# Sorting the routed tokens in two passes, with a first item table made within the attention

## The diff under test

Quads 0 to 4 and quads 5 to 7 are sorted apart: there are 32 groups (two passes of 16 experts), each with its region in `routed`. A first table, for turn 0 alone, is made in the last steps of the attention from the choices of quads 0 to 4; a second, for all other turns, is made within turn 0, from those of all quads. There are now at most 64 + 31 = 95 items, run as 96 in 6 turns. Three shared halves (not seven) are done ahead of the items, two in each of the turns 1 to 4, one in turn 5, and four (not five) behind the items. Results of quads 0 to 4 are loaded back when the first 40 blocks are stored, and the last additions and stores are spread otherwise.

```diff
+PASSES = 2
+GROUPS = PASSES * EXPERTS
+QPASS = 5
-REGION = TOKENS + P
+REGION = QPASS * QTOK + P
...
-MAX_ITEMS = BLOCKS + EXPERTS - 1
+BPASS = QPASS * QUAD * TOP_K
+MAX_ITEMS = BLOCKS + GROUPS - 1
...
-AHEAD = 7
-PIECES = TURNS - 1
+AHEAD = 3
+PAIRED = 4
+PIECES = PAIRED + TURNS - 1
...
-DUE = {3: (0,), 2: (1,), 1: (2, 3)}
+DUE = {4: (0, 1), 3: (2,), 2: (3,), 1: (4,)}
+PE_TABLE, DVE_TABLE = (0, 2, 4, 8), (1, 3, 5, 9)
...
+        slots_of = {2: [{"gate": 0, "silu": 2, "up": 4, "product": 6, "down": 8, "add": 10},
+                        {"gate": 9, "silu": 11, "up": 12, "product": 14, "down": 15, "add": 15}],
+                    1: [{"gate": 1, "silu": 3, "up": 5, "product": 8, "down": 10, "add": 13}], 0: []}
...
@@ SP
-            sp.wait_ge(scat[1], 16 * QUAD * TOP_K * (NQ // 2 - 1))
+            sp.wait_ge(scat[0], 16 * QUAD * TOP_K * QPASS)
+            sp.wait_ge(t_pads[0], 16 * EXPERTS)
             sp.wait_ge(t_table, 2)
-            at = values(sp, table[0:1, T_ROW, 0:FIRST], EXPERTS * REGION)
+            at = values(sp, table_0[0:1, T_ROW, 0:BODY], GROUPS * REGION)
+            for j in range(BODY):
                 sp.dma_start(XS[:, j, :], routed[bass.ds(at[j], P), :]).then_inc(xs[j], 16)
...
+            pads(1)
+            sp.wait_ge(t_table, 3)
+            load(1, rows(1))
+            sp.wait_ge(scat[1], 16 * QUAD * TOP_K * (NQ - QPASS))
+            sp.wait_ge(t_pads[1], 16 * EXPERTS)
+            with sp.Fori(2, TURNS) as it:
                 load(it, rows(it))
+            for s_ in ysc[0]:
+                sp.wait_ge(s_, 16 * BPASS // 4)
+            for q in range(QPASS):
+                results_of(q)
+            for s_ in ysc[1]:
+                sp.wait_ge(s_, 16 * (BLOCKS - BPASS) // 4)
...
@@ DVE
+                if s == QPASS + 3:
+                    table_counts(pZ, 0)
+                if s == QPASS + 4:
+                    table_items(pZ, 0)
...
+                if s == QPASS + 3:
+                    table_ends(pZ, 0)
+                if s == QPASS + 4:
+                    table_rows(pZ, 0)
+                if last:
                     norm2(s - 2)
...
-            dve.wait_ge(t_cnt, 1)
...
-            for i in range(2, AHEAD - 1):
+            for i in range(AHEAD):
                 shared_h(i)
+            for i in range(AHEAD):
                 shared_add(i)
+            dve.wait_ge(t_table, 2)
             dve.wait_ge(t_zero, 32)
...
+                    if first and j in DVE_TABLE:
+                        (table_counts, table_ends, table_items, table_rows)[DVE_TABLE.index(j)](pAT, 1)
...
-            body(0, True)
-            with dve.Fori(1, TURNS) as it:
-                body(it, False)
+            body(0, True, 0)
+            dve.wait_ge(t_table, 3)
+            with dve.Fori(1, PAIRED + 1) as it:
+                body(it, False, 2)
+            with dve.Fori(PAIRED + 1, TURNS) as it:
+                body(it, False, 1)
...
@@ PE
+                if s == QPASS + 3:
+                    table_counts(pZ, 0)
+                if s == QPASS + 4:
+                    table_items(pZ, 0)
...
                     shared_gu(2)
                     hold(pAT, 10)
+                    table_rows(pZ, 0)
                 if last:
                     z_t(s - 2)
...
             hold(pAT, 4)
-            pe.wait_ge(c_cha, NQ)
+            for i in range(AHEAD):
+                shared_d(i, i)
             pe.wait_ge(c_slot, NQ)
...
             pe.wait_ge(t_table, 2)
-            body(0, True)
+            body(0, True, 0)
+            pe.wait_ge(t_table, 3)
...
```

More of the change, by code:

```diff
@@ L56 @@
 C_BASE = C_IOTA + EXPERTS
-C_SLOT = C_BASE + EXPERTS
+C_SLOT = C_BASE + GROUPS
 C_CUM = C_SLOT + 1
[L59 to L63, removed]
+C_STRICT = C_CUM + GROUPS
+C_ONE = C_STRICT + GROUPS
+C_BLOCK = C_ONE + GROUPS
+C_NEXT = C_BLOCK + BLOCKS
+C_ALL = C_NEXT + GROUPS
 W_Q, W_KV, W_O, W_R = 0, D, 3 * D, 4 * D
@@ L163, in preln_block @@
         pad = sb("pad", [P, PAD_ROWS, ROW])
[L164 to L175, removed]
+        pad_at = sb("pad_at", [1, GROUPS], I32)
+        cnt_e = sb("cnt_e", [GROUPS, P])
+        ends_a = sb("ends_a", [GROUPS, 2, P], I32)
+        ends_b = sb("ends_b", [GROUPS, 2, P], I32)
+        top_b = sb("top_b", [GROUPS, P])
+        split = sb("split", [GROUPS, P])
+        before = sb("before", [P, GROUPS])
+        before_v = sb("before_v", [P, 2, GROUPS])
+        before_w = sb("before_w", [P, GROUPS])
         item = sb("item", [P, 3])
@@ L327, in _, with pads @@
             sp.dma_start(Y[:, BLOCKS * YROW:], pad[:, 0, :]).then_inc(t_zero, 16)
[L330 to L333, removed]
+            sp.wait_ge(t_still, 16 * (GROUPS + 1))
+            def pads(p):
+                sp.wait_ge(t_pad, 2 + p)
+                for at in values(sp, pad_at[0:1, p * EXPERTS:(p + 1) * EXPERTS], GROUPS * REGION):
+                    sp.dma_start(routed[bass.ds(at, P), :], pad[:, 0, :]).then_inc(t_pads[p], 16)
+            pads(0)
             def rows(it):
-                return values(sp, table[0:1, T_ROW, bass.ds(it * BODY, BODY)], EXPERTS * REGION)
+                return values(sp, table[0:1, T_ROW, bass.ds(it * BODY, BODY)], GROUPS * REGION)
             def load(it, at):
@@ L511, in _, with body @@
                 shared(i)
[L512 to L519, removed]
+            def body(it, first, pieces):
                 for j in range(BODY):
@@ L524, in body @@
                         silu(n - 1, (j - 1) % BODY)
[L525 to L529, removed]
-            body(0, True)
-            with act.Fori(1, TURNS) as it:
-                body(it, False)
+                    for k, at in pieces_of(it, pieces):
+                        if j == at["silu"]:
+                            act.wait_ge(h_gu, k + (AHEAD + 1))
+                            act.wait_ge(h_h, k + AHEAD)
+                            nc.scalar.activation(sh_s[0][:, 0:2 * WIDE], piece[:, 0:2 * WIDE], ACT.Silu).then_inc(h_silu, 1)
+            body(0, True, 0)
+            with act.Fori(1, PAIRED + 1) as it:
+                body(it, False, 2)
+            with act.Fori(PAIRED + 1, TURNS) as it:
+                body(it, False, 1)
             for k in range(3):
@@ L537, in _, with store @@
                     silu(ITEMS - 1, BODY - 1)
+            def store(q):
+                act.wait_ge(c_out, q + 1)
+                act.dma_start(out_v[q], quad(X1, q).rearrange("p (b f) -> p b f", b=SPQ)).then_inc(s_out, 16)
             for i in range(AFTER, HALVES):
                 shared(i)
-            for q in range(WHOLE):
-                act.wait_ge(c_out, q + 1)
-                act.dma_start(out_v[q], quad(X1, q).rearrange("p (b f) -> p b f", b=SPQ)).then_inc(s_out, 16)
+                for q in DUE.get(HALVES - i + 1, ()):
+                    store(q)
+            for q in range(DUE[1][0], WHOLE):
+                store(q)
             for i in range(2 * WHOLE, HALVES):
@@ L725, in newton, with table_counts, table_ends @@
                 shift1(q)
+            def table_counts(bank, phase):
+                dve.wait_ge(t_cnt, phase + 1)
+                of = slice(phase * EXPERTS, (phase + 1) * EXPERTS)
+                nc.vector.tensor_tensor(pad_at[0:1, of], bank[0:1, 256 + of.start:256 + of.stop],
+                                        CN[0:1, C_BASE + of.start:C_BASE + of.stop], ALU.add).then_inc(t_pad, 1)
+                nc.vector.tensor_copy(cnt_e[:, :], bank[0:GROUPS, 0:P]).then_inc(t_cnts, 1)
+            def table_ends(bank, phase):
+                dve.wait_ge(t_end, phase + 1)
+                end = bank[0:GROUPS, P:2 * P]
+                nc.vector.tensor_scalar(ends_a[:, 0, :], end, float(P - 1), None, ALU.add)
+                nc.vector.tensor_copy(ends_a[:, 1, :], end).then_inc(t_int, 1)
+                dve.wait_ge(t_int, phase + 1)
+                nc.vector.tensor_single_scalar(ends_b[:, :, :], ends_a[:, :, :], 7, ALU.arith_shift_right).then_inc(t_shift, 1)
+                dve.wait_ge(t_shift, phase + 1)
+                nc.vector.tensor_copy(top_b[:, :], ends_b[:, 0, :])
+                nc.vector.tensor_tensor(split[:, :], ends_b[:, 0, :], ends_b[:, 1, :], ALU.subtract).then_inc(t_split, 1)
@@ new lines, in table_items @@
+            def table_items(bank, phase):
+                dve.wait_ge(t_cum, phase + 1)
+                slot_id = CN[:, C_SLOT:C_SLOT + 1]
+                nc.vector.tensor_scalar(before[:, :], bank[:, 0:GROUPS], slot_id, None, ALU.is_le).then_inc(t_v, 1)
+                dve.wait_ge(t_v, phase * 8 + 1)
+                nc.vector.tensor_tensor(before_v[:, :, :], before[:, :].unsqueeze(1).to_broadcast([P, 2, GROUPS]),
+                                        bank[:, GROUPS:3 * GROUPS].rearrange("p (a e) -> p a e", a=2), ALU.mult).then_inc(t_v, 1)
+                nc.vector.tensor_reduce(item[:, 0:1], before[:, :], AX.X, ALU.add).then_inc(t_v, 1)
+                dve.wait_ge(t_v, phase * 8 + 3)
```

(146 more changed lines are left out.)

163 lines of the change are left out of this document (65 added, 98 removed).

## The program it belongs to

```
x = x + attention(layernorm(x))          # elu(q)+1 and elu(k)+1 as features, 16 heads of 8
z = layernorm(x)
top_vals, top_idx = top_k(z @ router_w.T, 2)         # 16 experts
gates = sigmoid(top_vals)
moe = sum over the two experts e of gate_e * ((silu(z @ gate_e_w) * (z @ up_e_w)) @ down_e_w)
shared = (silu(z @ sg.T) * (z @ su.T)) @ sd.T        # 256 hidden features
out = x + moe + shared
```

## The kernel as it stood

| what | before |
|---|---|
| median of 3 runs | 315.88 us (312.81 to 319.72) |
| the profiled execution's own time | 313.22 us |
| its span in the trace | 311.4 us |
| PE busy | 237.6 us, 76% |
| DVE busy | 163.3 us, 52% |
| ACT busy | 126.5 us, 41% |
| POOL busy | 123.3 us, 40% |
| mean granted clock of PE | 0.909 |

### Profiler output for the unedited kernel

The page is one execution under the profiler, slowest core; times in us unless marked ns, Lnnn a source line. Parts: engine busy times, 40 slices in busy tenths (PEclk is TensorE's granted clock), DMA queues, the critical chain, the costliest instruction groups (busy, mean ns, idle before and its releaser), DMA issues.

```text
span 311.4 us, 5386 instructions
## 1 busy us (share of the span) xinstructions
PE 237.6 (76%) x1334; PEld 187.2 (60%) x1335; DVE 163.3 (52%) x759; ACT 126.5 (41%) x341; POOL 123.3 (40%) x132
## 2 busy tenths in 40 slices
PE   6999984859486868667998787788777869785960
PEld 2567763647365656435687676666566757674850
DVE  4768975364737553524444454543453434442496
ACT  2778772646361612140025444344254434341210
POOL 0000073717272737275401464645634534745000
PEclk9999996879687969796799999999999989995996
DMA  7999930101010101013924333322322323111795
GB/s 247 435 222 230 305 110 26 53 17 53 18 51 17 58 23 52 17 57 92 118 53 88 84 97 92 81 75 76 103 58 70 83 68 83 44 34 36 254 385 178
DMA packets 26842, 33.06 MB, mean 106 GB/s; under 512 B 4531, under 2 KB 21046, under 8 KB 26694
## 3 DMA queue, kind: packets, MB, share of 16 engines
q1 hardware_dynamic: 18934, 21.16, 24.4%
q0 software_dynamic: 4096, 8.46, 8.7%
q10 hardware_dynamic: 3792, 3.21, 4.2%
HBM read 15.74 MB, written 12.75 MB: 91 GB/s over the span
## 4 chain that ended last, share of the span: by engine, by line
PE 66%; issue 17%; DVE 8%; ACT 5%; another core or an unknown queue 3%; DVEq 1%; ACTq 0%
PE pQ L1189 7%; PE pZ L1189 6%; PE pKVN L1045 6%; PE pKVN L1197 4%; PE pZ L989 3%; PE pKVN L1005 3%; PE pN L1005 3%; PE pN L1197 3%; PE pN L1096 3%; PE pN L1183 3%; PE pKV L1015 3%; PE pN L1061 2%; PE pKV L1035 2%; PE pKVN L1204 2%
## 5 line engine op out<-in xcount | busy, mean ns | idle before, releaser
L383 POOL DMA_INDIRECT routed<-ZB,ROWS x64 | 61.6, 963 | 90.5 <-DVE ROWS L711 73.5
L400 POOL DMA_INDIRECT results<-Y x64 | 61.4, 960 | 73.8 <-DVE Y L843 55.3
L1189 PE MATMUL pQ<-WF,attT 128*128 x80 | 26.1, 409 | 7.1 <-issue 4.0
L838 DVE SCALAR_TENSOR_TENSOR Y<-pN,XS,Y 128x128 f32 x40 | 14.0, 351 | 33.1 <-PE pKVN L1197 13.5
L838 DVE SCALAR_TENSOR_TENSOR Y<-pKVN,XS,Y 128x128 f32 x40 | 14.0, 350 | 31.5 <-PE pN L1197 11.3
L1189 PE MATMUL pZ<-WF,attT 128*128 x80 | 26.1, 409 | 4.0 <-issue 3.7
L498 ACT COPY attT<-pT 128x256 f32<-128x256 f32 (+1 forms) x42 | 15.2, 363 | 31.3 <-PE pT L1183 10.5
L498 ACT COPY attT<-pN 128x256 f32<-128x256 f32 (+1 forms) x41 | 15.1, 367 | 21.0 <-PE pN L1183 8.6
L1045 PE MATMUL pKVN<-WA,XNT 128*128 128x256 f32 x64 | 22.2, 508 | 0.0
L1105 PE MATMUL pZ<-chosen,tri 128*128 128x64 bf16 x8 | 1.6, 200 | 24.6 <-issue 24.2
L1045 PEld LDWEIGHTS pKVN<-WA,XNT 128*128 128x128 f32 x64 | 15.9, 259 | 3.4 <-ACT XNT L441 0.5
(11 more groups left out here) (192 smaller groups left out, 567.6 us busy)
## 6 DMA issues: line engine op xcount, KB each, us to landing
XS<-routed SPq DMA_DIRECT2D x80, 65.0 KB
Y<-pad SPq DMA_DIRECT2D x1, 4160.0 KB
WF<-w_ffn SPq DMA_DIRECT2D x1, 3456.0 KB, 14.7
ZB<-results SPq DMA_DIRECT2D x6, 512.0 KB, 6.0
X<-x SPq DMA_DIRECT2D x8, 256.0 KB, 5.5
routed<-pad SPq DMA_DIRECT2D x25, 65.0 KB, 13.1
out<-X ACTq DMA_DIRECT2D x6, 256.0 KB, 2.4
routed<-ZB,ROWS POOLq DMA_INDIRECT x64
```

The lines of the kernel that those rows point to most:

```text
L383: nc.gpsimd.indirect_dma_start(routed, bass.IndirectOffsetOnAxis(ap=ROWS[:, q, t, k:k + 1], axis=0), Z[:, q, t, k, :], None).then_inc(scat ...
L400: nc.gpsimd.indirect_dma_start(results, bass.IndirectOffsetOnAxis(ap=Y[:, b * YROW + D:b * YROW + D + 1].bitcast(U32), axis=0), Y[:, b * Y ...
L838: nc.vector.scalar_tensor_tensor(part, pY[j % 2], XS[:, j, D + 1:D + 2], part, ALU.mult, ALU.add).then_inc(s_y, 1)
L1189: nc.tensor.matmul(pGU[j % 2][:, 0:2 * EXP_DIM], xhT[:, j % 2, 0, :], WF[:, bass.ds(w, 2 * EXP_DIM)], start=True, stop=True).then_inc(s_gu, 1)
```

## Forecast, written ahead of the run

Bound after the attention by PE's order of work and its handshakes with DVE and ACT; -16 + 3 - 6 + 24 + 12 + 4 = +21 us, leaned to +17, giving 333 us, 320 to 344 eight times in ten.

## Timing with the edit

Slower: a run takes 1.6% more time than it did.

The changed kernel takes 322.35 us (median of 10 runs, 317.43 to 325.54) against 315.99 us before (median of 10 runs, 312.81 to 319.72). Some runs of each kernel fell in a slower state; over the fast runs alone the means are 320.2 and 315.1 us, a ratio of 1.0162 with a 95% interval of 1.0095 to 1.023. It is slower, by 1.6%, where 333 us was forecast; whether by more than 2% the interval does not decide. The profiled execution took 320.02 us with a span of 318.2 us (311.4 before).

A forecast was written before the change was run, and what follows sets the result against it.

The forecast's parts named there:

- earlier start: Between the last rows and the first item's transposes: gap of 23.3 us falls to an estimated 7 us, 16 us less.
- The step that failed: From the attention's end onwards: POOL's stores and the loads keep up, while PE's order of work and handshakes bind.
- attention: First table in the attention's last two steps holds back the last quad's second normalisation; charged 3 us.
- end: Tail, 25.7 us before: one half fewer, additions and stores spread under the other four; some 6 us shorter.
- extra turn: Ninety-six items run instead of 80, one more turn at 24.6 us from first item to first item: 24 us added.
- second pieces: Four turns get a second piece, about 3 us of PE each, partly filling idle time, partly stalling: 12 us added.
- second table: Its DVE chain, 6.5 us before, now sits among items that keep DVE busy: 4 us added.
- leaned to 17 us: Whole kernel: +17 instead of the summed +21 us, because turns lose time to waits that a second piece may fill.
- The way to 308 us: Strongest opposing case: second pieces free, extra turn only 14 to 15 us of PE work, gap closed nearly; about 308 us.

## Review

### Why the prediction was wrong: the direction held, the size did not

**What decided the outcome.** The items (blocks of 128 rows of one expert) run in turns, loop bodies of 16 items each; a piece is a half of the shared expert that is done within a turn. The changed kernel is 1.6% slower, 6.8 us between the two traces, because 39 us of added work among the items is offset by three savings: 15 us from an earlier start (17.5 us gained, 2.4 us lost in the attention), 4 us at the end, and 13 us that the forecast did not know of. These 13 us are stalls under GpSimd's stores. With all 64 stores of finished blocks moved behind the items, the stretch from the first item to the first shared half behind the items takes 91.8 us in the kernel before and 130.8 us in the changed one: +39.0 us of work. With the stores in place it takes 120.8 and 146.6 us. So the stores cost 29.0 us before and 15.9 us after. The span follows but for rounding: -15.1 + 39.0 - 13.1 - 3.9 is the +6.8 us between the two traces, 318.2 against 311.4 us.

**The step that failed.** The forecast took it that GpSimd's stores and the loads keep up with the items, so that the stores cost nothing; with that it read the price of a turn, 24 us, as if it were work. Its sum was -16 (earlier start) + 3 (attention) - 6 (end) + 24 (extra turn) + 12 (second pieces) + 4 (second table) = +21 us, and the 13.1 us of store stalls that went are nearly all of the way from there to +6.8. A store takes GpSimd 0.96 us and 0.30 us to the next, 1.26 us. The reference's choices of experts make 79 items with rows for 64 stores, so 1.26 x 64 / 79 = 1.02 us of GpSimd for an item, while a turn without stores runs at 18.7 / 16 = 1.17 us for an item. That leaves GpSimd little room, so a small delay is enough to make its stores follow each other without a pause (this much is argued from the two figures, not tried). In such rows, mostly about the third or fourth store, ACT and DVE stop for some 2 us at waits for PE whose work was over. The turn of 24.6 us that was taken for the forecast held 5.9 us more than the 18.7 us of a turn without stores.

**Why the change thinned them.** Sorting in two passes leaves more blocks that several groups share: 94 items with rows for the same 64 stores, and items made longer by a second piece. What each of the two gives was not tried apart. The stores come in pairs with pauses, and turns 2 to 4 take 22.3, 21.8 and 20.6 us with two pieces, less than the 23.3, 24.6 and 24.3 us of turns 1 to 3 with one piece before. That the spacing does it, more than the number, is shown from both sides: with the stores of the changed kernel let go in fours, the same 10 to 12 in a turn, these turns took 26.2, 28.9 and 25.2 us and the kernel 337.45 us instead of 322.35; with the stores of the kernel before held to spaced pairs, turns 1 to 3 took 20.1, 20.0 and 22.3 us.

**Point by point.**
- The earlier start, forecast as 16 us gained and 3 us lost in the attention, measured as 17.5 and 2.4 us: right, as far as single traces go. In four traces of kernels that are as before up to there the first item starts at 162.1 to 168.9 us, in four that are as changed at 149.8 to 154.0 us, so these terms hold to some us only.
- The extra turn, forecast at 24 us: added alone to the kernel before, it cost 19.4 us. Too high, for the reason above.
- The second pieces, forecast at 3 us each: 2.2 us a turn without stores. With one piece instead of two in the changed kernel, its turns 2 to 4 gave only 1 us in 64.7 us back, and in turn 3 four stores ran in a row again (from 241.6 to 246.4 us); with the four halves moved to the end the kernel took 327.93 us, 5.6 us more.
- The second table within turn 0, forecast at 4 us: turn 0 grew by 6.7 us, and by 10.7 us (14.5 to 25.3) when no results are stored beside the items of either kernel, since before it lost 3 us to eight stores. This term was too small. Its largest single gap is one of PE, 2.7 us at 151.4 us, which waited while ACT stood idle for 3.2 us beside the last quad's eight stores; before, these ran beside the shared halves. After that stretch of waiting the granted clock was 0.50, the lower level of 1.2 GHz, from 154.0 to about 164 us: a pair of matmuls that takes 0.60 us at the higher level took 1.06 us. PE was busy for 9.9 us of these 10, so up to some 5 us of the turn are the clock's, as an estimate. The shares of the table and the stores were not priced apart. The lines of the timeline:

```profile
151.11 0.27 PE L1260 MATMUL pT<-CN,XS 128*128 128x128 f32 x1
...
152.68 0.95 POOL L403 DMA_INDIRECT routed<-ZB,ROWS  x1 [0.30 <-issue]
...
153.66 0.27 ACT L515 COPY attT<-pN 128x128 f32<-128x128 f32 x1 [3.23 <-remote]
...
154.06 1.22 PE L1269 MATMUL pZ<-WF,attT 128*128 x2 [2.68 <-issue]
```

- The end, forecast at 6 us less: 3.9 us less.
- By chance the forecast's three terms for the items, 24 + 12 + 4 = 40 us, come to the 39.0 us that the work costs without stores, with a turn too dear and turn 0 too cheap in it: the 39.0 us are 18.7 us for the extra turn, 8.6 us for the second pieces, 10.7 us in turn 0 and 0.9 us in the last turn with the drain. The forecast was wrong by what it left out. It leaned to 17 us in the hope that second pieces fill idle time; the idle time did go, but because the stores moved apart.
- The way to 308 us that the forecast named, with second pieces that cost nothing and an extra turn at 14 to 15 us, did not come: the pieces cost 2.2 us each and the extra turn 18.7 to 19.4 us.
- Turn 1 of the changed kernel, 32.4 us, was not long for want of code or of the table: without stores beside it, it took 20.4 us. Eight stores, which wait for the second table, ran in a row from 169.9 to 179.7 us, over the end of turn 0 and the start of turn 1. So some 12 of the 15.9 us that the stores still cost fell in this one turn.

**What stays open** is the path by which a store of GpSimd holds up a wait of ACT and DVE for PE. The runs show that it goes with stores in a row, and the timelines that in several such rows both engines resume within 0.2 us of each other. The Trainium skill, "SBUF — State Buffer", section "SBUF: two separate sides", says that a DMA cannot be slowed by a compute operation nor the other way round, and that only DVE and GpSimd share ports, while PE and ACT never wait on anyone there. The traces do not contradict it on ports, but they show that it doesn't settle the matter: in turn 2 of the kernel before ACT sat for 2.40 us beside such stores with its input done. No run here tells whether the signals, the descriptors or the writes are what is slow.

### What to carry to other kernels

When a loop's turns take longer than their busiest engine, look what runs beside the gaps, on engines that nobody waits for too: here GpSimd has no line in the chain that ended last, and its stores cost 29 us of 311. Before a turn is used as the price of a further turn, split it into work and stall; a run with the suspected side work moved behind the loop does that with one line. And space stores from GpSimd: the same 10 to 12 in a turn cost little in pairs with pauses, and about 5 us a turn more in fours. They must still be done in time: with spaced pairs the kernel before took 313.17 us in its one run, no clear gain, since its stretch of items fell from 120.8 to 102.6 us but the stores left over made the end 14 us longer.

### What the runs showed of the hardware

Four indirect stores in a row on GpSimd (128 rows each, 1.26 us from one to the next) went with idle times of some 2 to 4 us on ScalarE and VectorE at once, in waits that went on after TensorE's work was finished; without any store the turns of the kernel before came out alike, at 18.75, 18.72 and 18.72 us. The attention has gaps of the same look: 4.27, 2.62, 3.96 and 3.38 us of "issue" and 3.77 us of an unknown queue stand in the chain of the kernel before between 77 and 141 us, while eight stores for each quad run. Whether they have the same cause was not tried.
